# The first head pair alone with full scores and turned probabilities, and the value tiles spread over three banks

## What was changed

Pair 0 leaves the loop. Its scores are made once, in full (three products of halves), with the queries on partitions, 512 keys to a bank, in the banks of the rough scores (first query tile) and banks 2 and 3 (second). VectorE's negated maximum, scaled, goes into the exponential as its bias, one value for each partition, so that no row of maxima is turned and no shift added. The probabilities then lie with queries on partitions; the sync engine turns their high and low halves by four transposing DMAs, issued among the loads of the feed-forward weights, and the value products read the turned tiles. The loop starts at step 1. All eight value tiles stand ahead of it, in banks 0, 1 and 7, spread among the work of pairs 0 and 1. VectorE's scan of the weights' low halves (low_halves) moves back by one step each, the last of them behind the first norm of the MLP. The mask constant becomes two rows. The orders of all engines ahead of the loop change with it.

```diff
 PV_END = 2 * QT * V1
-LAST_TILE = 2 * KT - 1
+VALUE_TILES = 2 * KT
+VALUE_BANKS = (0, 1, PV)
+FIRST_BANKS = (SC, 2)
 BOUND = SC + 1
...
         phi, plo = ([tensor(f"{n}{u}", [P, 2, 2, 2, OWN_TOKENS], F16) for u in range(2)] for n in ("phi", "plo"))
+        neg_0, power_0 = (tensor(n, [P, 2, 2]) for n in ("neg_0", "power_0"))
+        turned = [tensor(f"turned{t}", [P, 2, 2 * KT, P], F16) for t in range(QT)]
         rz = tensor("rz", [P, 2 * QT])
...
-            return ps[:, PV if j < 2 else KQ, 0:OWN_TOKENS]
+            return ps[:, KQ if j else PV, 0:OWN_TOKENS]
         def value_bank(n):
-            return n % ST_BANKS if n < LAST_TILE else PV
+            return VALUE_BANKS[n % len(VALUE_BANKS)]
...
                 sp.dma_start(rows[:].rearrange("p r d -> p (r d)"), a["rows"].to_broadcast([P, len(ROWS) * D])).then_inc(s["rows_in"], 16)
-                for g in range(FFN_GROUPS):
-                    sp.dma_start(wf[:, g, :], a["wf"][:, g, :]).then_inc(s["ffn_in"], 16)
+                def ffn_weights(groups):
+                    for g in groups:
+                        sp.dma_start(wf[:, g, :], a["wf"][:, g, :]).then_inc(s["ffn_in"], 16)
+
+                def turn_probabilities(t):
+                    sp.wait_ge(s["phi_made"], t + 1)
+                    sp.dma_start_transpose(turned[t][:, 0], phi[0][:, t].rearrange("p h t n -> p (h t n)")).then_inc(p_turned[t], 16)
+                    sp.wait_ge(s["plo_pool"], t + 1)
+                    sp.dma_start_transpose(turned[t][:, 1], plo[0][:, t].rearrange("p h t n -> p (h t n)")).then_inc(p_turned[t], 16)
+
+                ffn_weights(range(0, 6))
+                turn_probabilities(0)
+                ffn_weights(range(6, 8))
+                turn_probabilities(1)
+                ffn_weights(range(8, FFN_GROUPS))
                 sp.dma_start(wo[:], a["wo"]).then_inc(s["wo_in"], 16)
...
                     pe.wait_ge(s["zql_made"], 1)
-                    pe.wait_ge(s["ql_made"], j)
-                    if j >= 2:
-                        pe.wait_ge(s["kl_made"], j + 1)
+                    pe.wait_ge(s["kl_made"], j + 1)
                     w = tile(j)
                     split_product(queries_at(j), ((wqh[:, w], zqh[:]), (wql[:, w], zqh[:]), (wqh[:, w], zql[:])))\
                         .then_inc(s["q_out"], 1)
                 def value_tile(n):
-                    if n == LAST_TILE:
-                        pe.wait_ge(s["ql_made"], 2)
-
                     if n == 0:
                         pe.wait_ge(s["zv_made"], 1)
                         pe.wait_ge(s["wv_in"], 16)
-                    if n == 1:
-                        pe.wait_ge(s["v_scales_set"], 1)
                     if n == 2:
-                        pe.wait_ge(s["v_hi"], 1)
-                    if 3 <= n < LAST_TILE:
-                        pe.wait_ge(s["v_lo"], n - 2)
+                        pe.wait_ge(s["ql_made"], 1)
+                    if n >= len(VALUE_BANKS):
+                        pe.wait_ge(s["v_lo"], n - len(VALUE_BANKS) + 1)
                     pe.matmul(ps[:, value_bank(n), :], zv[:, tile(n // 2)], wv[:, n % 2 * 512:n % 2 * 512 + 512],
                               start=True, stop=True).then_inc(s["v_out"], 1)
+
+                def add_mask(bank):
+                    for h in A_B:
+                        ins = pe.matmul(ps[:, bank + h, S - 2:S], mask_row[HALF[h], 0:P], mask_row[HALF[h], P:P + 2],
+                                        start=False, stop=True)
+                    return ins
+
+                def first_scores(t):
+
+                    if t == 0:
+                        pe.wait_ge(s["kl_made"], 1)
+                        pe.wait_ge(s["ql_made"], 1)
+                        pe.wait_ge(s["constants_set"], 1)
+                        pe.wait_ge(s["v_scales_set"], 1)
+                    bank = FIRST_BANKS[t]
+                    for m, (w, k) in enumerate(((qh[0], kh[0]), (ql[0], kh[0]), (qh[0], kl[0]))):
+                        for h in A_B:
+                            ins = pe.matmul(ps[:, bank + h, :], w[HALF[h], tile(t)], k[HALF[h], :], start=m == 0,
+                                            stop=m == 2 and t > 0)
+                    if t == 0:
+                        ins = add_mask(bank)
+                    ins.then_inc(s["sc_out"], 1)
...
                         pe.wait_ge(s["qh_made"], j + 1)
-                        if j == 0:
-                            pe.wait_ge(s["constants_set"], 1)
-                            pe.wait_ge(s["v_scales_set"], 1)
+                        if j == 1:
+                            pe.wait_ge(s["exp_made"], 1)
                         else:
-                            pe.wait_ge(s["shift_made"], j)
+                            pe.wait_ge(s["shift_made"], j - 1)
                         if j >= 4:
...
-                    pe.wait_ge(s["shift_made"], j + 1)
-                    if j == 0:
-                        pe.wait_ge(s["v_lo"], LAST_TILE)
-                    else:
-                        pe.wait_ge(s["exp_made"], 2 * j)
+                    pe.wait_ge(s["shift_made"], j)
+                    if j == 1:
+                        pe.wait_ge(s["v_lo"], VALUE_TILES)
+                    pe.wait_ge(s["exp_made"], 2 * j)
                     for t in range(2):
...
+                def first_values(h):
+                    if h == 0:
+                        pe.wait_ge(s["ones_set"], 1)
+                        pe.wait_ge(s["v_lo"], VALUE_TILES)
+                    for q in range(QT):
+                        if h == 0:
+                            pe.wait_ge(p_turned[q], 32)
+                        dst = pv_at(0)[:, h, q, :]
+                        for t in range(KT):
+                            v = val[:, t, h, :]
+                            ph, pl = (turned[q][:, w, h * KT + t, :] for w in range(2))
+                            pe.matmul(dst, ph, v[:, 0:V1], start=t == 0, stop=False)
+                            pe.matmul(dst[:, 0:HD], ph, v[:, V_LO:VW], start=False, stop=False)
+                            ins = pe.matmul(dst, pl, v[:, 0:V1], start=False, stop=t == KT - 1)
+                    ins.then_inc(s["pv_out"], 1)
+
                 def values(j, h):
+                    if j == 0:
+                        first_values(h)
+                        return
                     u = j % 2
-                    if j == 0 and h == 0:
-                        pe.wait_ge(s["ones_set"], 1)
-                        pe.wait_ge(s["v_lo"], 2 * KT)
                     if h == 0:
...
                         pe.wait_ge(s["plo_pool"], 2 * LAST)
-                        pe.wait_ge(s["shift_made"], PAIRS)
+                        pe.wait_ge(s["shift_made"], PAIRS - 1)
                     else:
...
                 pe.matmul(ps[:, BOUND, 0:1], w_top[:].to_broadcast([P, P]), zb[:], start=True, stop=True).then_inc(s["bound_out"], 1)
+                first_scores(0)
                 value_tile(1)
-                scores(0, 0)
+                first_scores(1)
+                keys(1)
                 value_tile(2)
+                queries(1)
                 value_tile(3)
-                scores(0, 1)
-                keys(1)
-                turn_maxima(0)
+                scores(1, 0)
                 value_tile(4)
-                queries(1)
+                keys(2)
+                scores(1, 1)
                 value_tile(5)
+                turn_maxima(1)
                 value_tile(6)
-
-                for i in range(LAST):
+                queries(2)
+                value_tile(7)
+
+                for i in range(1, LAST):
                     if is_pair(i + 2):
...
                         queries(i + 2)
-                    if i == 0:
-                        value_tile(LAST_TILE)
-                    if is_pair(i - 1):
-                        values(i - 1, 0)
+                    values(i - 1, 0)
                     turn_maxima(i + 1)
                     if is_pair(i - 2):
                         turn_att(i - 2)
-                    if is_pair(i - 1):
-                        values(i - 1, 1)
+                    values(i - 1, 1)
                 shifted(LAST, 0)
...
                     act.wait_ge(s["k_out"], j + 1)
-                    if j >= SLOTS:
-                        act.wait_ge(s["st_out"], 2 * (j - SLOTS) + 2)
+                    if j == SLOTS:
+                        act.wait_ge(s["sc_out"], 2)
+                    if j > SLOTS:
+                        act.wait_ge(s["st_out"], 2 * (j - SLOTS - 1) + 2)
                     act.activation(kh[j % SLOTS][:], ps[:, KQ, :], ACT.Identity, bias=col("bk", j)).then_inc(s["kh_made"], 1)
                 def queries_hi(j):
                     act.wait_ge(s["q_out"], j + 1)
                     act.activation(qh[j % SLOTS][:], queries_at(j), ACT.Identity, bias=col("bq", j)).then_inc(s["qh_made"], 1)
+                def first_exp(t):
+                    act.wait_ge(s["powers_made"], t + 1)
+                    for h in A_B:
```

(109 more changed lines are left out.)

## What the kernel has to compute

```python
def _L0_attn_ref(x, ...):                                   # B=4, S=512, D=128, H=16, HD=64, SMAX=sqrt(128)
    q = (_ln(x, lnq_s, lnq_b) @ Wq + bq).reshape(Bq, Sq, H, HD).transpose(0, 2, 1, 3)
    k = (_ln(x, lnk_s, lnk_b) @ Wk + bk).reshape(Bq, Sq, H, HD).transpose(0, 2, 1, 3)
    v = (_ln(x, lnv_s, lnv_b) @ Wv + bv).reshape(Bq, Sq, H, HD).transpose(0, 2, 1, 3)
    scores = jnp.einsum('bhqd,bhkd->bhqk', q, k) / SMAX
    mask = jnp.triu(jnp.full((Sq, Sq), -999.0, dtype=scores.dtype), k=Sq - 1)
    p = jax.nn.softmax(scores + mask, axis=-1)
    att = jnp.einsum('bhqk,bhkd->bhqd', p, v).transpose(0, 2, 1, 3).reshape(Bq, Sq, AHD)
    h = att @ Wo + bo + x
    y = _ln(h, lnm_s, lnm_b)
    return jax.nn.gelu(y @ W1 + b1) @ W2 + b2 + h
def _L0_ffn_ref(x, ...):                                    # 128 -> 512 -> 512 -> 512 -> 128
    h = jax.nn.silu(_tlin(x, w1_w, w1_s)) * _tlin(x, w2_w, w2_s)
    h = jax.nn.gelu(_tlin(h, h1_w, h1_s), approximate=False)
    h = jax.nn.gelu(_tlin(h, h2_w, h2_s), approximate=False)
    return _tlin(h, w3_w, w3_s)
x = x + _layernorm(_L0_attn_ref(_layernorm(x), ...))
x = x + _layernorm(_L0_ffn_ref(_layernorm(x), ...))
```

## Baseline

| what | value |
|---|---|
| time, median of 3 runs | 113.37 us (112.73 to 113.86) |
| profiled execution: its time, its span on the slowest core | 113.0 us, 110.9 us |
| busy PE, DVE, ACT, POOL | 84%, 73%, 61%, 45% of the span |
| chain that ended last, by engine | PE 47%, DVE 22%, ACT 8%, DMA 8%, issue 7%, POOL 5% |
| exponential, 128x1024 (ACT L626) | 1021 ns each |
| high half of probabilities (ACT L634) | 1058 ns each |
| their low half (POOL L742) | 2142 ns each |
| high half of a value tile (ACT L641) | 686 ns each |

### Profiler output for the unedited kernel

One profiled execution on the slowest core, in us unless ns is written; L12 is line 12 of the kernel. 1 busy time (PEld: TensorE's weight loads), 2 busy tenths in 40 slices (PEclk: granted clock), 3 DMA queues, 4 the chain that ended last, 5 costly groups with the idle time before them and its releaser, 6 DMA issues.

```text
span 110.9 us, 2509 instructions; the slowest of 8 cores (109.2 to 110.9 us)
## 1 busy us (share of the span) xinstructions
PE 93.1 (84%) x1004; PEld 71.9 (65%) x1004; DVE 81.3 (73%) x174; ACT 67.4 (61%) x95; POOL 50.4 (45%) x48
## 2 busy tenths in 40 slices
PE   0297889899769799999999899988999979899910
PEld 0296333538447579697888878887848439789810
DVE  0354769799669989797979999798364753956962
ACT  4033955474996669697895959799006935852400
POOL 3146695000685545838386776260041222723520
PEclk9999999999999999999999999999999999999995
DMA  1988999930000000000000000000000000000001
GB/s 34 272 234 237 314 335 324 219 122 6 0 0 0 3 6 0 6 3 0 6 0 0 6 0 0 6 0 0 6 0 0 0 0 0 0 6 0 3 6 47
DMA packets 3180, 6.10 MB, mean 55 GB/s; under 512 B 352, under 2 KB 1120, under 8 KB 3168
## 3 DMA queue, kind: packets, MB, share of 16 engines
q1 hardware_dynamic: 2880, 5.77, 18.3%
q10 hardware_dynamic: 288, 0.16, 0.5%
HBM read 5.80 MB, written 0.13 MB: 53 GB/s over the span
## 4 chain that ended last, share of the span: by engine, by line
PE 47%; DVE 22%; ACT 8%; DMA 8%; issue 7%; POOL 5%; SPq 1%; POOLq 1%; DVEq 0%; ACTq 0%
PE ps L340 9%; DMA wqk<-in_wq 8%; PE ps L235 5%; DVE neg L822 4%; PE ps L300 4%; PE ps L281 3%; PE ps L326 3%; PE ps L362 3%; DVE val L850 3%; PE ps L363 2%; PE ps L364 2%; PE ps L509 2%; PE ps L515 2%; POOL plo L742 2%; ACT p L626 2%
## 5 line engine op out<-in xcount | busy, mean ns | idle before, releaser
L742 POOL TENSOR_TENSOR plo<-p,phi 128x1024 f16<-128x1024 f32 x14 | 30.0, 2142 | 25.9 <-ACT phi L634 23.7
L822 DVE TENSOR_REDUCE neg<-ps 128x2 fp32r<-128x1024 f32 x16 | 19.6, 1225 | 2.6 <-PE ps L303 2.4
L626 ACT ACTIVATE p<-ps 128x1024 f32<-128x1024 f32 x16 | 16.2, 1021 | 7.9 <-PE ps L340 7.9
L634 ACT ACTIVATE phi<-p 128x1024 f16<-128x1024 f32 x15 | 15.9, 1058 | 1.1
L362 PE MATMUL ps<-val,phi 128*128 128x65 f16 x112 | 11.7, 193 | 0.2 <-issue 0.2
L363 PE MATMUL ps<-val,phi 128*128 128x64 f16 x112 | 11.7, 194 | 0.0
L364 PE MATMUL ps<-val,plo 128*128 128x65 f16 x112 | 11.6, 192 | 0.0
L362 PEld LDWEIGHTS ps<-val,phi 128*128 128x128 f16 x112 | 10.2, 96 | 0.7 <-issue 0.3
L363 PEld LDWEIGHTS ps<-val,phi 128*128 128x128 f16 x112 | 10.3, 97 | 0.1
L364 PEld LDWEIGHTS ps<-val,plo 128*128 128x128 f16 x112 | 10.3, 99 | 0.0
L416 PE MATMUL ps<-given 128*128 128x128 f32 x31 | 5.9, 365 | 4.8 <-DMA given<-in_given 4.8
(11 more groups left out here) (170 smaller groups left out, 237.1 us busy)
## 6 DMA issues: line engine op xcount, KB each, us to landing
wf<-in_wf SPq DMA_DIRECT2D x11, 256.0 KB, 10.3
wqk<-in_wk SPq DMA_DIRECT2D x1, 512.0 KB, 5.7
wqk<-in_wq SPq DMA_DIRECT2D x1, 512.0 KB, 8.4
wv<-in_wv SPq DMA_DIRECT2D x1, 512.0 KB, 9.4
wo<-in_wo SPq DMA_DIRECT2D x1, 512.0 KB, 13.8
x<-in_x SPq DMA_DIRECT2D x1, 256.0 KB, 3.8
rows<-in_rows SPq DMA_DIRECT2D x1, 192.0 KB, 9.5
w1m<-in_w1m SPq DMA_DIRECT2D x1, 128.0 KB, 12.4
```

Source lines behind the costliest of these rows:

```text
L626: act.activation(p32[g][:].rearrange("p h t n -> p (h t n)"), ps[:, ST + 2 * g:ST + 2 * g + 2, :].rearrange("p b n -> p (b n)"), ACT.Exp, ...
L634: act.activation(phi[j % 2][:, g].rearrange("p h t n -> p (h t n)"), p32[g][:].rearrange("p h t n -> p (h t n)"), ACT.Copy).then_inc(s["ph ...
L742: pool.tensor_tensor(plo[j % 2][:, g], p32[g][:], phi[j % 2][:, g], ALU.subtract).then_inc(s["plo_pool"], 1)
L822: dve.tensor_reduce(neg[j % 2][:, t, :].rearrange("p (h w) -> p h w", h=2)[:, :, 0], ps[:, SC:SC + 2, :], AX, ALU.max, negate=True).then_i ...
```

## On the chip

Slower: a run takes 3.8% more time than it did.

| | before | changed |
|---|---|---|
| time, median | 113.09 us (10 runs) | 117.85 us (10 runs) |
| ratio, 95% interval | | 1.0381 [1.0334, 1.0428]: slower |
| profiled execution, its span on the slowest core | 113.0 us, 110.9 us | 115.32 us, 113.2 us |
| mean granted TensorE clock, by core | 0.980 to 0.990 | 0.951 to 0.979 |
| busy PE, DVE, ACT, POOL | 84%, 73%, 61%, 45% | 84%, 72%, 60%, 44% |

The account below looks back on a forecast made before the run. TensorE was taken to bound the kernel from the fourth key product, VectorE and ScalarE before it. Work, waiting and stall, less savings, gave plus 0.8 or minus 0.7 us on 113.37; forecast 113.5 us, 8 in 10 between 111.9 and 115.5.

Parts of the forecast that it names:

- the prediction's sum: Start of the key product at 37.93 us: 38.7 with the stall on Pool, 37.2 without; plus 0.8 or minus 0.7 us.
- A second term: Copy of the second pair's maxima on VectorE, beside Pool's two subtractions of pair 0: another 1.7 us.
- TensorE sets the pace from the fourth key product on: Loop: key products start 6.3 us apart, no later step changes; only the start at 37.93 us counts.
- VectorE's work, 14.3 us, and 2 us of waiting for ScalarE: Ahead of the second pair's shifted scores: VectorE's work from 15.16 ends at 29.5 us without waits; waiting adds 2 us.
- The copy of the second pair's maxima stalls about 1.7 us beside Pool: VectorE's copy falls beside Pool's two subtractions of pair 0, 2.15 us each; such a copy took 1.43 us before.
- The stall costs what it lasts: VectorE's copy beside Pool adds 1.7 us to the sum; the last value half then ends near 33.5 us.
- The turned probabilities land some microseconds before their use: Turning DMAs of pair 0: their results should arrive some microseconds before they are used.
- the sentence on the other side: Strongest way to slower: weights queue behind turns, VectorE stops at its first scan, TensorE loses clock around 24 to 29 us; 115.5 us.
- the prediction's sum without the stall: Key product of 37.93 us starts at 37.2 if the copy does not stall on Pool: minus 0.7 us on 113.37.

## Afterwards

### Why the prediction was wrong

The prediction was 113.5 us, between 111.9 and 115.5. The kernel took 117.85 us, ratio 1.0381 [1.0334, 1.0428].

The main cause is the place of the feed-forward weights. Five of their eleven groups were issued between and behind the four turning DMAs, which wait for Pool's low halves of the probabilities; the last landed at 38.84 us in the trace, on the slowest core. VectorE works in order, and its first scan of the weights stands ahead of the query half that TensorE's next key product needs, so the whole loop waited. With nothing changed but the eleven groups issued ahead of the turns, the kernel took 114.48 us, ratio 1.0147 [1.0103, 1.0192]. The first scan reads one group and waits for all eleven; whether a wait for its own group would have been enough was not run.

The step that failed is this wait: the prediction's sum had it at nothing. It measured 1.24 us on the traced core, 0.34 to 2.45 by core, and taking it away was worth 2.3 points of the ratio. A second term was too small: the stall of a copy on VectorE was priced at what it lasts, without the half clock on TensorE behind it.

Point by point:

- *TensorE sets the pace from the fourth key product on, so the change is worth what it does to that product's start.* Right in the trace. It started at 40.09 instead of 37.93 us, where the sum had 38.7, and from there to the end took 73.1 us instead of 73.0.
- *VectorE's work, 14.3 us, and 2 us of waiting for ScalarE.* The waiting was right: up to the fourth value half (the low half of a value tile) VectorE waited 0.19, 0.74 and 1.06 us. The work filled only 13.2 us, since its records overlap a little, and began 0.55 us earlier than the sum had it. Later value halves waited another 2.89 us (1.68 and 1.21), mostly for TensorE at half the clock. So the end of the last value half, 33.5 us in the sum and 34.05 in the trace, came near by luck.
- *The copy of the second pair's maxima stalls about 1.7 us beside Pool.* Right in mechanism and somewhat large: it took 1.50 us, 1.33 more than the 0.17 of a free copy. It began at 26.14 and ended at 27.64, with Pool's pair of subtractions (23.39 to 27.61).
- *The stall costs what it lasts.* This failed. TensorE, which waited for that copy, was busy for 0.31 us of the 2 us from 26 us on, and then had a granted clock of 0.50, the level of 1.2 GHz, until about 33 us; value tiles took 2.02 instead of 1.02 us, ScalarE and through it VectorE waited for them. With the weights ahead and extra products of the identity matrix in TensorE's waits, the clock stayed at full and the time fell from 114.48 to 113.15 us (ratio 1.0147 to 1.0001); with the weights ahead and Pool's second subtraction held back behind the copy instead, so that the copy did not stall, it fell to 112.09 us. With both, it took 112.38 us (ratio 0.9952). So of what the stall cost, some 1.5 points of the ratio were the clock, and the 0.5 left for the stall itself is not clear of noise. The Trainium skill (TensorE: Matmul & The Clock Gate, Part 1) says that the throttled state is the default and "activity releases the throttle"; the trace agrees in so far as the clock was back at 1.00 from 34 us on, after TensorE had been busy without a gap from 28 us. Not every wait cost the clock: in the kernel before TensorE was busy for 0.82 us of the 2 us from 32 us on, and the clock stayed at 1.00.
- *The turned probabilities land some microseconds before their use.* True of the turns: in the changed kernel the last of them, issued at 29.16, landed at most 5.3 us later, and the value products that read them began at 37.26, straight behind the query products. But the sum stopped there, and did not follow what stood behind the turns in the same order of issue. From the end of the last value half to the key product it had 5.2 us; the trace has 6.04, with the 1.24 us at the scan in it. The late weights and the lost clock appeared only in the sentence on the other side, at 115.5 us.
- *That sentence's price.* Right in mechanism and too low (115.5 against 117.85 us), and the two losses are not a plain sum. Where TensorE's clock was kept up at the copy by the identity products, without moving the weights, the kernel took 118.85 us: VectorE only came earlier to a scan that could not start, and on the slowest core 2.81 us of waiting there were followed by half clock from 41 us on. Where the copy was freed without moving the weights, it took 119.19 us, with a wait of 5.56 us at the scan.

With the weights issued first and the copy freed, the new form of the first pair took 112.09 us, ratio 0.9922 [0.9892, 0.9952], against the kernel before. So with these two repairs the form was worth 0.8%, near the prediction's sum without the stall (0.7 us less), and the order of its DMAs and of Pool's work turned it into a loss. The kernel before has a stalled copy of its own, 1.42 us at 35.28 us, and was not run with that one freed, so how much of the 0.8% is the form is not shown. Left open is how much longer than in the trace the timed runs of the changed kernel waited for weights: the trace is of an execution of 115.32 us, 2.5 us under the median. With the weights first the traced execution (114.62 us) and the median (114.48 us) agree, which fits a longer wait for weights in the timed runs but does not show it.

### What to carry to other kernels

A transfer that must wait for computed data holds back every load that the same engine issues behind it (here five groups of weights, issued from 26.8 us on where the first six were issued by 7.3 us): issue what needs nothing first, and follow each moved load to its first reader, above all a reader that is itself only a side job in an in-order engine. When several waits lie behind one another, curing an earlier one shows nothing, or a loss, until the last one is cured: holding Pool's second subtraction back behind VectorE's copy cost 1.9 points of the ratio (1.0381 to 1.0566) with the weights late and gained 2.2 (1.0147 to 0.9922) with them early. A wait that leaves TensorE nearly idle can cost more than it lasts: freeing a stall of 1.3 us gained 2.4 us of the median, as on most cores the products behind it had run at half the clock.

### What had not been expected of the hardware

A turning DMA of 128 x 1024 two-byte elements (256 KB), from on-chip memory to on-chip memory, kept the sync engine for 1.22 to 2.00 us, where the issue of a group of weights, also 256 KB, took 0.42 to 0.78; it landed 2.9 to 5.3 us after its issue (all on the slowest core of the changed kernel; on another core up to 7.0 us). So the four turns alone are some 5.7 us (1.29 + 1.22 + 1.22 + 2.00) in which that engine starts no other load.
